# Expert tiles: registers read one tile ahead, transpositions placed before the gate products, the expert found by halving, empty tiles branched over on TensorE, VectorE and ScalarE

### What is the reference?

```python
xn = _layernorm(x)                       # x: (8, 2048, 1024)
x = x + attn(xn, Wq, Wk, Wv, Wproj, ...) + ffn(xn, gate_w, ...)

# attn: 8 heads, each the difference of two causal softmax maps,
#   attn1 - lam * attn2, times v, layernorm, then out @ Wproj.T
# ffn:
topw, topi = jax.lax.top_k(sigmoid(xf @ gate_w.T + lb_bias), 2)     # 8 experts, 2 of them for a token
for e in range(8):
    sel = (topi == e).any(-1)
    y = (silu(xf @ gate[e].T) * (xf @ up[e].T)) @ down[e].T          # 1024 -> 512 -> 1024
    out = out + where(sel[:, None], y * wmean[e], 0)
out = out + shared_mlp(x)
```

### Which lines change?

The tables hold other values: tabN is the number of the expert where a tile begins one and 8 elsewhere, tab2 is the weight buffer, or 2 for an empty tile. TensorE reads both for tile j+1 while it is at tile j. The expert is found by three comparisons of a register, and one semaphore counts up by a power of two. The order on TensorE becomes xgr transpositions of tile j+1, hro transpositions of tile j-1, gate products of tile j, down products of tile j-1. From tile 32 on, TensorE, VectorE and ScalarE each branch on tab2: in an empty tile they take only the waits and raise the semaphores. The xgr transpositions and the DMAs of empty tiles stay. The fence before the projection is replaced by waits on TensorE's last instruction and, for the gathers, on the stores; the second oT buffer lies elsewhere and is loaded two tiles before the end; the projection uses PSUM banks 6, 7, 4 and 5.

```diff
+    def unless(self, reg, val, q0, n0):
+        part = list(enumerate(self.q))[q0:]
+        self.q = self.q[:q0]
+        waits, incs = self.waits, self.incs
+        n1 = self.n
+
+        def f(e):
+            with e.If_eq(reg(), val):
+                n = n0
+                for i, fn in part:
+                    if i in waits:
+                        fn(e)
+                    if i in incs:
+                        if n:
+                            e.wait_ge(self.sem, n)
+                        e.sem_inc(self.sem, 1)
+                        n += 1
+                assert n == n1
+            with e.Else():
+                for _, fn in part:
+                    fn(e)
+        self.q.append(f)
...
+        x = ts(V, n40[:, :], n40[:, :], -8.0, 8.0, AL.mult, AL.add, x)
+        x = tt(V, n40[:, :], n40[:, :], e40[:, :], AL.max, x)
         rt_done.append(vcp(tabN[:, :], n40[:, :], x))
...
+        y = ts(V, n40[:, :], io40[:, :], endt[:, 8:9], 2.0, AL.is_ge, AL.mult, V.tok, a)
+        a = tt(V, m40[:, :], m40[:, :], n40[:, :], AL.max, a, y)
         rt_done.append(vcp(tab2[:, :], m40[:, :], a))
...
         if i in (0, 4) and x >= 2:
-            end = (end_gu if i == 0 else end_dn)[x - 2]
-            G.q.append(lambda e: e.wait_ge(end, 1))
+            end = end_gu if i == 0 else end_dn
+            G.q.append(lambda e: e.wait_ge(end, 2 ** (x - 1)))
...
+    def pe_regs(j):
+        PE.q.append(lambda e: e.reg_load(r_pe[2 * (j % 3)], tabN[0:1, j:j + 1]))
+        PE.q.append(lambda e: e.reg_load(r_pe[2 * (j % 3) + 1], tab2[0:1, j:j + 1]))
+
     def pe_expert(j, end, ld):
 
+        def leaf(e, lo, hi):
+            if hi - lo == 1:
+                e.sem_inc(end, 2 ** lo)
+                e.wait_ge(ld[lo], 1)
+                return
+            mid = (lo + hi) // 2
+            with e.If_lt(r_pe[2 * (j % 3)], mid):
+                leaf(e, lo, mid)
+            with e.Else():
+                leaf(e, mid, hi)
 
         def f(e):
-            e.reg_load(reg[0], tabN[0:1, j:j + 1])
-            e.reg_load(reg[1], tabE[0:1, j:j + 1])
-            with e.If_eq(reg[0], 1):
-                for x in range(E):
-                    with e.If_eq(reg[1], x):
-                        for y in range(x):
-                            e.sem_inc(end[y], 1)
-                        e.wait_ge(ld[x], 1)
+            with e.If_lt(r_pe[2 * (j % 3)], E):
+                leaf(e, 0, E)
         PE.q.append(f)
 
     def pe_either(j, body):
 
         def f(e):
-            e.reg_load(reg[2], tab2[0:1, j:j + 1])
-            with e.If_eq(reg[2], 1):
+            with e.If_eq(r_pe[2 * (j % 3) + 1], 1):
                 body(e, 1)
             with e.Else():
                 body(e, 0)
...
+    MAYBE = 2 * T // 128
+
+    def pe_unless(j, q0, n0):
+
+        if j >= MAYBE:
+            PE.unless(lambda: r_pe[2 * (j % 3) + 1], 2, q0, n0)
...
+    def maybe(j, f):
+
+        if j < MAYBE:
+            f(j)
+            return
+        at = []
+        for lane, r in ((S, r_s), (V, r_v)):
+            lane.q.append(lambda e, r=r: e.reg_load(r[0], tab2[0:1, j:j + 1]))
+            at.append((lane, r, len(lane.q), lane.n))
+        f(j)
+        for lane, r, q0, n0 in at:
+            if len(lane.q) > q0:
+                lane.unless(lambda r=r: r[0], 2, q0, n0)
...
+    pe_regs(0)
+    xg_tr(1)
     m_gu(0)
...
     for j in range(NTILE):
         if j:
+            if j + 1 < NTILE:
+                xg_tr(j + 1)
+            m_ht(j - 1)
             m_gu(j)
-        m_post(j)
+            maybe(j - 1, m_hc)
+        maybe(j, m_post)
...
         if j + 1 < NTILE:
-            xg_tr(j + 1)
-        if j >= 1:
-            m_dn(j - 1)
-        m_ht(j)
+            pe_regs(j + 1)
         if j + 2 < NTILE:
             xg_load(j + 2)
         if j >= 1:
+            m_dn(j - 1)
+            maybe(j - 1, m_y)
             y_store(j - 1)
+        if j == NTILE - 2:
+            oT.append(nc.alloc_sbuf_tensor_at("oT1", [128, 8, 2, 256], BF16, offset=lo1).ap())
+            SP.need(xgr_free)
+            o_load(2)
...
+    m_ht(NTILE - 1)
+    maybe(NTILE - 1, m_hc)
     m_dn(NTILE - 1)
+    maybe(NTILE - 1, m_y)
     y_store(NTILE - 1)
...
-    oT.append(A.take("oT1", [128, 8, 2, 256], BF16))
...
-    f5 = fence()
-    for lane in (V, S, SP, G):
-        lane.need(f5)
+    SP.need([PE.tok])
+    G.need([PE.tok, *yR.all()])
...
-    pb_free = [*gt_free, *db2]
+    pb_free = [mo["htf"], ep[31, "cp"], *xt_free]
+    p_bank = [6, 7, 4, 5]
...
-        if t % 2 == 0 and t:
+        if t % 2 == 0 and t >= 4:
             o_load(t)
...
-                    tk = mm(bk[2 * k + co], oT[kk][:, h, hl, c0:c0 + 128],
+                    tk = mm(bk[p_bank[2 * k + co]], oT[kk][:, h, hl, c0:c0 + 128],
```

More of the change, by code:

```diff
@@ L40, in __init__ @@
         self.tok = None
+        self.waits = set()
+        self.incs = set()
     def need(self, toks):
@@ L48, in need @@
                 self.seen[id(h)] = v
+                self.waits.add(len(self.q))
                 self.q.append(lambda e, h=h, v=v: e.wait_ge(h, v))
@@ L57, in do @@
         sem = self.sem
+        self.incs.add(len(self.q))
         self.q.append(lambda e: fn(e).then_inc(sem, 1))
@@ L60, in do @@
         return self.tok
+    def unless(self, reg, val, q0, n0):
[19 more added lines that the diff above has]
+        self.q.append(f)
+        self.waits = {i for i in waits if i < q0}
+        self.incs = {i for i in incs if i < q0}
     def run(self, e):
@@ L236, in build_program @@
     slot = P.take("slot", [128, 2, 16], U32)
-    tabE = P.take("tabE", [128, 40], I32)
     tabN = P.take("tabN", [128, 40], I32)
@@ L819, in routing @@
         x = tt(V, n40[:, 1:40], e40[:, 1:40], e40[:, 0:39], AL.not_equal, a, x)
-        rt_done.append(vcp(tabE[:, :], e40[:, :], a))
+        x = ts(V, n40[:, :], n40[:, :], -8.0, 8.0, AL.mult, AL.add, x)
+        x = tt(V, n40[:, :], n40[:, :], e40[:, :], AL.max, x)
         rt_done.append(vcp(tabN[:, :], n40[:, :], x))
         yield
-        x = a
-        a = vcp(m40[:, :], e40[:, :], x)
+        a = vcp(m40[:, :], e40[:, :], a)
         for st in range(2, 8, 2):
@@ L1069, in build_program @@
     rd_dn = [nc.alloc_semaphore(f"ln{i}") for i in range(E)]
-    end_gu = [nc.alloc_semaphore(f"eg{i}") for i in range(E)]
-    end_dn = [nc.alloc_semaphore(f"en{i}") for i in range(E)]
+    end_gu = nc.alloc_semaphore("egu")
+    end_dn = nc.alloc_semaphore("edn")
     wx = nc.alloc_sbuf_tensor_at("wx", [128, 2, 2048], F32, offset=M0 + 96 * 1024).ap()
@@ L1387, in build_program @@
     assert not hjobs
-    def pe_expert(j, end, ld):
-        def f(e):
-            e.reg_load(reg[0], tabN[0:1, j:j + 1])
-            e.reg_load(reg[1], tabE[0:1, j:j + 1])
-            with e.If_eq(reg[0], 1):
-                for x in range(E):
-                    with e.If_eq(reg[1], x):
-                        for y in range(x):
-                            e.sem_inc(end[y], 1)
-                        e.wait_ge(ld[x], 1)
+    regs = []
+    for lane, m in ((PE, 6), (V, 1), (S, 1)):
+        rl = []
+        regs.append(rl)
+        lane.q.append(lambda e, rl=rl, m=m: rl.extend(e.alloc_register(f"rg{i}") for i in range(m)))
+    r_pe, r_v, r_s = regs
+    def pe_regs(j):
+        PE.q.append(lambda e: e.reg_load(r_pe[2 * (j % 3)], tabN[0:1, j:j + 1]))
+        PE.q.append(lambda e: e.reg_load(r_pe[2 * (j % 3) + 1], tab2[0:1, j:j + 1]))
+    def pe_expert(j, end, ld):
+        def leaf(e, lo, hi):
[8 more added lines that the diff above has]
+                leaf(e, mid, hi)
+        def f(e):
+            with e.If_lt(r_pe[2 * (j % 3)], E):
+                leaf(e, 0, E)
         PE.q.append(f)
-    reg = []
-    PE.q.append(lambda e: reg.extend(e.alloc_register(f"rg{i}") for i in range(3)))
     def pe_either(j, body):
         def f(e):
-            e.reg_load(reg[2], tab2[0:1, j:j + 1])
-            with e.If_eq(reg[2], 1):
+            with e.If_eq(r_pe[2 * (j % 3) + 1], 1):
                 body(e, 1)
@@ L1414, in f @@
                 body(e, 0)
+        PE.n += 1
+        PE.incs.add(len(PE.q))
         PE.q.append(f)
+    MAYBE = 2 * T // 128
+    def pe_unless(j, q0, n0):
+        if j >= MAYBE:
+            PE.unless(lambda: r_pe[2 * (j % 3) + 1], 2, q0, n0)
     gt_free = [ex_tok[NI - 1], ex_tok[NI - 2]]
@@ L1424, in m_gu @@
         pe_expert(j, end_gu, rd_gu)
+        q0, n0 = len(PE.q), PE.n
         PE.need([*xg_tok[j], *gt_free])
@@ L1437, in m_gu @@
         pe_either(j, body)
-        PE.n += 1
         tk = PE.tok = (sem, PE.n)
         gm[j] = tk
+        pe_unless(j, q0, n0)
     def m_post(j):
@@ L1460, in m_ht, with m_hc @@
                          *mo[j, "hl"], mo.get("htf"), sig=hl == 1 and ic == 3)
+        pe_unless(j, q0, n0)
         mo[j, "ht"] = tk
-        mo["htf"] = mo[j, "hc"] = scp(hTm[k].rearrange("p a b c -> p (a b c)"), psb[:, 6, :], tk,
-                                      dm.get(j - 2))
+    def m_hc(j):
+        k = j % 2
```

(16 more changed lines are left out.)

### Where does the old version spend its time?

How to read it: one execution, slowest core, us unless ns; L and a number is a source line. 1 busy time by engine, 2 the same in 40 slices (tenths; PEclk the granted TensorE clock), 3 DMA queues, 4 the chain that set the end, 5 groups by cost and what they waited for, 6 DMA issues and landing times.

```text
span 2988.5 us, 54822 instructions; the slowest of 8 cores (2979.9 to 2988.5 us)
## 1 busy us (share of the span) xinstructions
PE 2639.8 (88%) x20073; PEld 1493.9 (50%) x20396; DVE 1339.1 (45%) x2281; ACT 1188.9 (40%) x1962; POOL 386.8 (13%) x256
## 2 busy tenths in 40 slices
PE   5799898898899999788898888888989888989799
PEld 3445444444344444366776766764444444444344
DVE  6524666665741122266777777772122211111233
ACT  3434555554220121167777777773122211111000
POOL 0000000000000000000100100003634555310111
PEclk9899999899999999999999999999999999999899
DMA  5645555552453512543333441103434444321376
GB/s 183 169 113 124 114 107 110 104 106 72 133 168 110 167 53 60 165 125 110 94 103 111 125 110 41 41 26 93 156 119 162 151 135 135 107 77 59 129 232 210
DMA packets 181194, 351.95 MB, mean 118 GB/s; under 512 B 11296, under 2 KB 105120, under 8 KB 180896
## 3 DMA queue, kind: packets, MB, share of 16 engines
q1 hardware_dynamic: 152192, 240.85, 26.4%
q0 software_dynamic: 28704, 106.97, 14.3%
HBM read 260.74 MB, written 116.39 MB: 126 GB/s over the span
## 4 chain that ended last, share of the span: by engine, by line
PE 58%; DVE 14%; ACT 13%; issue 8%; DMA 5%; SPq 1%; DVEq 0%; ACTq 0%; POOL 0%; POOLq 0%
PE psum L182 35%; PE psum L1432 14%; PE psum L1479 7%; DVE t1b L190 3%; DVE pl L190 3%; ACT p L210 3%; PE psum L186 2%; DMA SH<-xsb 2%; ACT xqs L210 2%; DVE oo L198 1%; ACT stag L207 1%; ACT osq L1268 1%; DMA oT<-OD 1%; ACT ph L207 1%; ACT obf L210 1%
## 5 line engine op out<-in xcount | busy, mean ns | idle before, releaser
L182 PE MATMUL psum<-wb,xnT 128*128 128x512 bf16 x2215 | 524.9, 393 | 15.2 <-DVE wb L190 5.1
L182 PE MATMUL psum<-vt,ph 128*128 128x129 bf16 (+1 forms) x4352 | 409.4, 221 | 79.6 <-DVE pl L190 52.6
L1432 PE MATMUL psum<-gub,xgT 128*128 128x512 bf16 x1833 | 413.2, 384 | 29.8 <-issue 23.0
L182 PEld LDWEIGHTS psum<-vt,ph 128*128 128x128 bf16 x4352 | 345.6, 99 | 150.6 <-issue 122.5
L182 PE MATMUL psum<-vt,pl 128*128 128x129 bf16 x2176 | 393.5, 224 | 0.0
L182 PEld LDWEIGHTS psum<-wb,xnT 128*128 128x128 bf16 x2304 | 226.8, 101 | 280.4 <-issue 46.1
L190 DVE TENSOR_TENSOR pl<-p,ph 128x1024 bf16<-128x1024 f32 (+1 forms) x288 | 335.8, 1166 | 62.0 <-ACT ph L207 30.2
L182 PE MATMUL psum<-xnT,guw 128*128 128x512 bf16 x1505 | 336.7, 384 | 8.4 <-DVE t2b L190 3.5
L210 ACT ACTIVATE p<-psum 128x1024 f32<-128x1024 f32 (+1 forms) x288 | 279.7, 971 | 74.2 <-PE psum L182 72.8
L1432 PEld LDWEIGHTS psum<-gub,xgT 128*128 128x128 bf16 x1872 | 183.2, 99 | 246.8 <-issue 40.3
L1479 PE MATMUL psum<-dnb,hTm 128*128 128x512 bf16 x915 | 214.9, 393 | 48.5 <-issue 35.0
(11 more groups left out here) (193 smaller groups left out, 2855.5 us busy)
## 6 DMA issues: line engine op xcount, KB each, us to landing
wx<-wexp POOLq DMA_DIRECT2D x42, 1024.0 KB, 6.2
xqb<-xrem POOLq DMA_DIRECT2D x56, 512.0 KB, 6.1
XG<-zer SPq DMA_DIRECT2D x39, 512.0 KB, 5.3
xgr<-XG SPq DMA_DIRECT2D x39, 512.0 KB, 5.4
YD<-yb SPq DMA_DIRECT2D x39, 512.0 KB, 3.6
wld<-wsgu SPq DMA_DIRECT2D x32, 512.0 KB, 4.6
wld<-wqkv SPq DMA_DIRECT2D x24, 512.0 KB, 6.0
xr<-xloc SPq DMA_DIRECT2D x16, 512.0 KB, 5.0
```

The costliest lines, as they stand in the source:

```text
L182: return PE.do(lambda e: e.matmul(o, lhsT, rhs, start=start, stop=stop, skip_group_check=skip), *toks, sig=sig)
L1432: x = e.matmul(bk[g], xgT[k][:, hl, cci, :], gub[p][:, cci, wl, g * 512:g * 512 + 512], start=cci == 0 and hl == 0 and wl == 0, stop=cci = ...
```

### How long did it take before?

| | us |
|---|---|
| time, median of 3 runs | 2992.93 (2991.73 to 3060.41) |
| the profiled execution's own time | 2990.08 |
| its span, slowest core (core 6) | 2988.5 |
| the other cores' spans | 2979.9 to 2988.2 |
| TensorE busy in the span | 2639.8 (88%) |
| expert tiles, 2042 to 2806 us: TensorE busy | 683.72 of 764.00 |
| projection from 2840 us on: TensorE busy | 141.62 of 148.50 |

### What was predicted before the run?

The prediction took TensorE to bound the expert stage, busy for 684 of 764 us. Its terms, 55 + 23 + 13 - 11 = 80 us saved, gave 2913 us, with a range of 2875 to 2950.

### Did it help?

Faster: a run takes 3.4% less time than it did.

| | before | after |
|---|---|---|
| ratio of the times, 95% interval | 1 | 0.9658 (0.961 to 0.9706) |
| median of 4 runs, us | 3026.67 (2991.73 to 3270.69) | 2893.39 (2883.09 to 3088.05) |
| profiled execution: its own time, and the span of core 6, us | 2990.08, 2988.5 | 2883.09, 2881.5 |
| spans of the other cores, us | 2979.9 to 2988.2 | 2865.1 to 2876.1 |

The kernel became faster by 3.4%, about 102 us. The medians hold some runs disturbed on the chip's side; the ratio, and every time and ratio further down, is without them.

The account below looks back on a forecast made before the run.

Parts of the forecast that it names:

- That TensorE sets the time of the expert stage, and that its "issue" pauses count in full: Expert stage: TensorE, busy 684 of 764 us, sets the time; what comes off its sequence comes off the span.
- 55 us from pauses: TensorE's waits before gate and down products: some 15 us from ordinary waits, 6 us from each of seven changes of expert.
- That the down products gain by standing behind 10 us of gate products: TensorE's order in expert tiles: 10 us of gate products right ahead hide the down products' branches; counted within the 55 us.
- 23 us from two empty tiles: Last expert's tiles: skipping two empty ones gives back some 23 us, each still paying an estimated 6 us.
- the forecast's 6 us for a tile: Empty tile: transpositions, a row load, a store and a chain of semaphores still cost an estimated 6 us.
- 13 us from the wait for oT: Projection: the 13.22 us wait for oT goes, counted as 13 us.
- 11 us taken off for new costs: Added branches from tile 32 on, a pause at gate products, a lower clock after skipped tiles: 11 us against the gains.
- The other side: Jumps stall TensorE's sequencer 1.5 us more at both products of 39 tiles, about 117 us, ending near 3030; no separate chance.

### Why was the prediction right, and which of its steps were not?

The forecast of 2913 us, 80 us faster, held in direction and range; the kernel took 0.9658 of the time before, about 102 us less. The main cause of the outcome is TensorE's own instruction stream in the expert tiles: the search for the expert and the register loads in front of the products. Between the gate products of tile 2 and those of tile 36 on core 6, which ends last, both kernels do the same work; there 74.9 of the 107.0 us between the two profiled spans were gained. Putting back search, register loads and order, with the skipping of empty tiles and the new tail kept, gave all of that back (670.2 us, where the kernel before had 656.5 and the changed one 581.7) and brought the time to 0.997 of that before (0.993 to 1.001).

- **That TensorE sets the time of the expert stage, and that its "issue" pauses count in full: right.** The 57.4 us of idle time that went from that stretch came off its length. In the kernel before, 49.3 of its 67.0 us of idle time ended with "issue"; most of the rest was put down to VectorE and ScalarE, and went as well.
- **55 us from pauses: mis-sized, 74.9 measured.** For ordinary tiles 15 us were forecast; the step from tile to tile fell from a mean of 17.51 us to 16.88, over 34 steps some 21 us. For each of seven changes of expert 6 us were forecast (with the 15 that makes 57, put down as 55), out of some 8.8 us that the forecast saw there (pauses of 3.3 and 4.4 us, and 1.1 us of slower products behind them). The changes gave the other 53 us or so, 7.6 each: one pause of 0.9 us is left at each, and it leaves the granted clock at 1.00. The lower clock was part of the price: the products themselves take 11.7 us less, at a mean granted clock of 1.00 in place of 0.98. Before, six of the seven groups of down products behind a pause at a change took 6.46 to 7.04 us in place of 5.35, one of them beginning at a granted clock of 0.50.
- **That the down products gain by standing behind 10 us of gate products: wrong.** With the order alone put back, the same stretch took 581.73 us against 581.65, idle for the same 9.6 us. With short branches every tile has one short place where they show, mostly ahead of the gate products in one order and ahead of the down products in the other; moving it removes nothing. On top of the old search and loads the old order cost 3.7 us on core 6, and between -2.7 and 12.6 on the eight cores, so a few us there stay open. What removed the pauses was making the branch work short. Putting back the eight comparisons alone cost 29.1 us in the stretch (17 to 25 on the other cores, to tile 35; the time rose by about 14 us, to 0.9706 of that before), the register loads alone 27.2 us (0.9748), both, with a third load in each tile, 84.8 us.
- **23 us from two empty tiles: right in sum, of which 19 us are shown to be the skipping.** From tile 36 to the projection the kernel took 60.1 us and takes 36.9, 23.3 less. With no tile skipped it takes 56.0: 19.1 us come from the skipping, and the time rises by about 17 us without it. The other 4 us come with the rest of the change. Two steps of 16.88 us are saved, and pauses of 5.79 and 6.80 us around the skipped tiles are paid, close to the forecast's 6 us for a tile.
- **13 us from the wait for oT, the projection's input buffer: the step failed, and the total hides it.** The wait of 13.22 us came after two output tiles because the second buffer was loaded late. With an early load, the next reload waits instead, two output tiles later. It was 4.24 us in the changed kernel, but 12.45 us in the one without skipping, whose tail is otherwise the same. The profile shows 9.3 us less from the projection to the end on this core, but over the eight cores between 1.3 us more and 9.3 less, 4.2 less on average.
- **11 us taken off for new costs: too much.** The new pauses at the gate products are 0.92 us for each change, 6.4 us in all, and are already taken off in the 74.9; the skipped tiles' pauses were already in the 6 us. The forecast ended 22 us high. Against the 107.0 us between the spans its 80 us lack 27: 20 in the pauses and these 11, less the 4 that the tail gave short.
- **The other side, jumps that stall the sequencer by 1.5 us at each product of each tile: did not happen.** Ordinary tiles start without a pause, and no run here shows such a price.

Open are two things. The kernel with all three parts put back is 13.7 us slower in the stretch than the kernel before (busy 597.8 against 589.5 us; 2.3 to 18.5 us on the eight cores, to tile 35); added branches in the last five tiles and a granted clock of 0.96 in place of 0.98 are in it, but it wasn't taken apart. And why search and loads together cost 84.8 us, and singly 29.1 and 27.2, is only partly seen: of the 28.5 us between, some 18 are pauses before the gate products, where a third load and more semaphore increments stand, and 8 are pauses before the down products whose source wasn't tried.

### What carries over to other kernels?

Where an engine branches on run-time values, its own loads and comparisons belong in the sum: here they showed wherever little work was queued in front of them, and a pause that they cause can cost twice, once as idle time and once in the lower clock of the products behind it. Shorten that work (load registers a step ahead, search by halving) before reordering around it: once it was short, the order only moved the place where it showed (581.73 against 581.65 us). When a wait on a double buffer is removed at its first use, look at where the next reload will wait.

### What did the runs show of the hardware?

A register load from SBUF on TensorE is dear beside its products: with two loads in place the ordinary pauses were mostly 0.2 to 0.5 us, with three (and the long search, which ordinary tiles jump over) mostly 0.7 to 0.9 us, so a third load costs an estimated 0.4 us, where a gate product takes 0.22 (48 in 10.31 us).

Five comparisons more at a change of expert cost 1.38 us (2.15 to 2.59 us, mean 2.30, in place of 0.86 to 0.96, mean 0.92), an estimated 0.28 us each. The Trainium skill, Advanced Engine Details and Errata, "Control Flow Timing", gives about 108 ns for a compare-and-branch, an estimated 0.54 us for five; the measurement is more than twice that and decides here.

Two pauses of the same 2.15 us before the same 48 products, in the same execution, ended in 10.31 and in 12.22 us, at a granted clock of 1.00 and of 0.73 over the first 2.6 us. A pause of that length sometimes brings the clock down and sometimes not, so the sum of such pauses does not give the time that they cost.

Semaphore increments on TensorE show too. With the old search and loads put back, where the search raises its semaphore twice at the first change and eight times at the last, the pause at a change grew from 3.75 to 4.83 us, an estimated 0.2 us for an increment; with one increment at every change it stayed at 0.86 to 0.96 us.
